# Between scan and attention: known tiles of the first pair of heads rotated, turned and split ahead of the last tile, value gates searched before output gates, no idle matmuls

### What is the reference?

```python
def attn(feature, wq_w, wq_b, w2_w, w2_b, ln_g, ln_b):      # feature: 8 x 512 x 128, window W = 64
    q = feature @ wq_w + wq_b
    def step(buf, q_i):                                      # buf: the last 64 value rows
        ki = concat([buf, zeros(B, 1, D)])
        alpha = softmax(einsum('bwd,d->bw', q_i[:, None] * ki, w2_w) + w2_b)
        v_i = einsum('bwd,bw->bd', ki, alpha)
        return concat([buf[:, 1:], v_i[:, None]]), v_i
    _, vs = scan(step, feature[:, :W], q[:, W:])             # 448 serial steps
    v = concat([feature[:, :W], vs])
    return layer_norm(tanh(v) * feature + feature, ln_g, ln_b)

def gate(x, Wsel):                                           # top 2 of E = 8 experts, each of H = 16 heads
    s = sigmoid(einsum('bsd,hed->bhse', x, Wsel))
    return s * one_hot(top_k(s, 2)).sum(-2)

def moe_attn(x, Wq, Wk, Wv, Wo, Wsel_v, Wsel_o):             # head width 64
    q, k = rope(x @ Wq), rope(x @ Wk)                        # the first 32 of 64 columns are rotated
    v = einsum('bsd,bhse,hedp->bhsp', x, gate(x, Wsel_v), Wv)
    att = softmax(q @ k.T / 8)
    return einsum('bhsp,bhse,hepd->bsd', att @ v, gate(x, Wsel_o), Wo)

def ffn(src):
    src = ln(src + moe_attn(src), ln1_g, ln1_b)
    return ln(src + relu(src @ W1 + b1) @ W2 + b2, ln2_g, ln2_b)

x = x + attn(ln(x), ...)
x = x + ffn(ln(x), ...)
```

### What was edited?

The last known tile of the first pair (tile 2) is rotated on its own, between `x2n` and the split of the last tile. The three known tiles are then turned and split into high and low parts while the last tile is on its way (`known_turned`, `known_high`, `known_low`), and only the last tile of 128 tokens is rotated, turned and split after its projection; the parts go to other PSUM banks. The search for the gates' two largest, one pass over 256 columns for value and output gates together, becomes two searches of 128 columns: that of the values goes ahead of the first slot, that of the outputs into slots 1 and 2. The first value product comes ahead of slot 0; the low parts of the second head and the second value product go to slot 0, after `smax`. Twelve matmuls that only kept TensorE busy (`keep_clock(12)`) are removed ahead of the turning of `x2n`, two stay.

```diff
 LAST_TOKENS = slice(KNOWN * P, S)
+KNOWN_TOKENS = slice(0, KNOWN * P)
 TILES_OF_TOKENS = P // TILE
...
         qk_sb = sb("qk_sb", [P, ST, 4, PD])
-        rot2 = sb("rot2", [P, 2, 4, NROT])
+        rotations = sb("rotations", [P, 2, 4, NROT])
         sq = sb("sq", [P, 2, S], F32R)
...
             v_mm qk_mm qk_read vm_ready v_ready qk_ready qk_transposed qk_high kh_cleared kh_ready qk_low
+            first_mm first_ready first_read
+            known_turned known_high known_low
             s_mm s_max s_exp p_transposed pT_ready o_mm u_ready u_transposed uT_sb uT_low wo_split sum_inverted y_mm yT_ready z_transposed
...
 
-            return bank[3 if (n, head) == (0, 1) else 6]
+            return bank[{(0, 0): 1, (0, 1): 3}.get((n, head), 6)]
+
+        def turned_of(n, head, part):
+
+            return bank[5 if head else 0][:, 0:P] if (n, part) == (0, LAST_TOKENS) else head_bank(n, head)[:, part]
 
...
 
+            def known_high_parts(head):
+                act.wait_ge(s["known_turned"], head + 1)
+                qa, ka = halves[head], halves[1 - head]
+                turned = turned_of(0, head, KNOWN_TOKENS)
+                nc.scalar.mul(sq[qa, head, KNOWN_TOKENS], turned[qa, :], PD ** -0.5)
+                nc.scalar.copy(sk[ka, head, KNOWN_TOKENS], turned[ka, :]).then_inc(s["known_high"], 1)
+
             def high_parts(n, head):
+                part = LAST_TOKENS if n == 0 else slice(0, S)
                 act.wait_ge(s["qk_transposed"], 2 * n + head + 1)
                 qa, ka = halves[head], halves[1 - head]
-                turned = head_bank(n, head)
-                nc.scalar.mul(sq[qa, head, :], turned[qa, :], PD ** -0.5)
-                nc.scalar.copy(sk[ka, head, :], turned[ka, :]).then_inc(s["qk_high"], 1)
+                turned = turned_of(n, head, part)
+                nc.scalar.mul(sq[qa, head, part], turned[qa, :], PD ** -0.5)
+                nc.scalar.copy(sk[ka, head, part], turned[ka, :]).then_inc(s["qk_high"], 1)
 
...
             act.wait_ge(s["x2_transposed"], 1)
-            nc.scalar.copy(XTn[:, LAST_TOKENS], bank[3][:, 0:P]).then_inc(s["xtn_ready"], 1)
+            nc.scalar.copy(XTn[:, LAST_TOKENS], bank[0][:, 0:P]).then_inc(s["xtn_ready"], 1)
             act.wait_ge(s["xtn_ready"], 1)
...
             nc.scalar.activation(gates, bank[5][:, 0:G * E], ACT.Exp, scale=-1.0).then_inc(s["e_gate"], 1)
+            known_high_parts(0)
             act.wait_ge(s["e_held"], 1)
...
             nc.scalar.activation(gates, gates, ACT.Exp, scale=-1.0).then_inc(s["e_gate"], 1)
-            for head in range(2):
-                high_parts(0, head)
-                keys_again(0, head)
+            high_parts(0, 0)
+            keys_again(0, 0)
+            known_high_parts(1)
+            high_parts(0, 1)
+            keys_again(0, 1)
             for hp in range(PAIRS):
...
                 dve.wait_ge(s["qk_mm"], b * (PAIRS * 2) + hp * 2 + part + 1)
-                x = bank[5 if (hp, part) == (0, 0) else 6][:].rearrange("p (t a r) -> p t a r", t=2, a=4)
-                o = qk_sb[:, 2 * part:2 * part + 2, :, :]
-                hr = NROT // 2
                 if part == 0:
...
                 dve.wait_ge(s["qk_ready"], b * (PAIRS * 2) + hp * 2 + part)
+                begin = 2 * part if (hp, part) != (0, 1) else KNOWN
+                rotated(bank[5 if (hp, part) == (0, 0) else 6], begin, 2 * part + 2, s["qk_read"], s["qk_ready"])
+
+            def rotated(bank_, begin, end, read, ready):
+
+                n = end - begin
+                x = bank_[:].rearrange("p (t a r) -> p t a r", t=2, a=4)[:, begin % 2:begin % 2 + n, :, :]
+                o = qk_sb[:, begin:end, :, :]
+                rot2 = rotations[:, begin % 2:begin % 2 + n, :, :]
+                hr = NROT // 2
 
                 def table(t, a, z):
-                    return t[:, 2 * part:2 * part + 2, a:z].unsqueeze(2).to_broadcast([P, 2, 4, z - a])
+                    return t[:, begin:end, a:z].unsqueeze(2).to_broadcast([P, n, 4, z - a])
 
...
                 done(nc.vector.tensor_tensor(rot2[:, :, :, hr:], x[:, :, :, 0:hr], table(sin_t, hr, NROT), ALU.mult))
-                nc.vector.tensor_copy(o[:, :, :, NROT:], x[:, :, :, NROT:]).then_inc(s["qk_read"], 1)
-                nc.vector.tensor_tensor(o[:, :, :, 0:NROT], o[:, :, :, 0:NROT], rot2[:], ALU.add).then_inc(s["qk_ready"], 1)
+                nc.vector.tensor_copy(o[:, :, :, NROT:], x[:, :, :, NROT:]).then_inc(read, 1)
+                nc.vector.tensor_tensor(o[:, :, :, 0:NROT], o[:, :, :, 0:NROT], rot2, ALU.add).then_inc(ready, 1)
 
...
 
-            def low_parts(n, head):
+            def low_parts_of(n, head, part):
 
-                m = 2 * n + head
                 qa, ka = halves[head], halves[1 - head]
-                dve.wait_ge(s["qk_high"], m + 1)
-                turned = head_bank(n, head)
-                nc.vector.scalar_tensor_tensor(sq[ka, head, :], turned[qa, :], PD ** -0.5,
-                                               sq[qa, head, :].bitcast(F32), ALU.mult, ALU.subtract)
-                nc.vector.tensor_tensor(sk[qa, head, :], turned[ka, :], sk[ka, head, :].bitcast(F32), ALU.subtract)\
-                    .then_inc(s["qk_low"], 1)
+                turned = turned_of(n, head, part)
+                nc.vector.scalar_tensor_tensor(sq[ka, head, part], turned[qa, :], PD ** -0.5,
+                                               sq[qa, head, part].bitcast(F32), ALU.mult, ALU.subtract)
+                return nc.vector.tensor_tensor(sk[qa, head, part], turned[ka, :], sk[ka, head, part].bitcast(F32),
+                                               ALU.subtract)
+
+            def known_low_parts(head):
+
+                dve.wait_ge(s["known_high"], head + 1)
+                low_parts_of(0, head, KNOWN_TOKENS).then_inc(s["known_low"], 1)
+
+            def low_parts(n, head):
+
+                dve.wait_ge(s["qk_high"], 2 * n + head + 1)
+                low_parts_of(n, head, LAST_TOKENS if n == 0 else slice(0, S)).then_inc(s["qk_low"], 1)
 
...
 
-            largest_g = gmax[:].unsqueeze(2).to_broadcast([P, G, E])
-
-
-            def largest_of(x):
-                done(nc.vector.tensor_reduce(gmax[:], x, AX, ALU.max))
-
-            def where_largest(x):
-                done(nc.vector.tensor_tensor(candidates_g, x, largest_g, ALU.is_equal))
-                done(nc.vector.tensor_tensor(candidates_g, candidates_g, rank_g, ALU.mult))
-                largest_of(candidates_g)
-
             def hold_gates():
...
 
-            def first_choice():
-                dve.wait_ge(s["e_gate"], 3)
-                largest_of(gates_g)
-                where_largest(gates_g)
-                done(nc.vector.tensor_tensor(chosen_g, largest_g, rank_g, ALU.is_equal))
-                done(nc.vector.scalar_tensor_tensor(others, chosen, -4.0, gates, ALU.mult, ALU.add))
-
-            def second_largest():
-                largest_of(others_g)
-                where_largest(others_g)
+            def search(i):
 
-            def second_choice():
-                done(nc.vector.tensor_tensor(candidates_g, largest_g, rank_g, ALU.is_equal))
-                done(nc.vector.tensor_tensor(chosen, chosen, candidates, ALU.add))
-                done(nc.vector.tensor_tensor(gv[:, KNOWN, :], chosen[:, 0:H * E], gates[:, 0:H * E], ALU.mult))
+                part, heads = slice(i * H * E, (i + 1) * H * E), slice(i * H, (i + 1) * H)
+                here = [x[:, part] for x in (gates, candidates, chosen, others)]
+                gates_h, candidates_h, chosen_h, others_h = here
+                gates_g, candidates_g, chosen_g, others_g = (grouped(x) for x in here)
+                largest_g = gmax[:, heads].unsqueeze(2).to_broadcast([P, H, E])
+                rank_g = rank[:].unsqueeze(1).to_broadcast([P, H, E])
+
+                def largest_of(x):
+                    done(nc.vector.tensor_reduce(gmax[:, heads], x, AX, ALU.max))
+
+                def where_largest(x):
+                    largest_of(x)
+                    done(nc.vector.tensor_tensor(candidates_g, x, largest_g, ALU.is_equal))
+                    done(nc.vector.tensor_tensor(candidates_g, candidates_g, rank_g, ALU.mult))
+                    largest_of(candidates_g)
+
+                def first():
+                    where_largest(gates_g)
+                    done(nc.vector.tensor_tensor(chosen_g, largest_g, rank_g, ALU.is_equal))
+                    done(nc.vector.scalar_tensor_tensor(others_h, chosen_h, -4.0, gates_h, ALU.mult, ALU.add))
+
+                def second():
+                    where_largest(others_g)
+                    done(nc.vector.tensor_tensor(candidates_g, largest_g, rank_g, ALU.is_equal))
+                    done(nc.vector.tensor_tensor(chosen_h, chosen_h, candidates_h, ALU.add))
+                    return nc.vector.tensor_tensor((gv, go)[i][:, KNOWN, :], chosen_h, gates_h, ALU.mult)
 
-            def output_gates():
```

(91 more changed lines are left out.)

### Where does the old version spend its time?

One profiled execution on the slowest core, in us unless ns is written; L12 is line 12 of the kernel. 1 busy time (PEld: TensorE's weight loads), 2 busy tenths in 40 slices (PEclk: granted clock), 3 DMA queues, 4 the chain that ended last, 5 costly groups with the idle time before them and its releaser, 6 DMA issues.

```text
span 712.8 us, 18188 instructions; the slowest of 8 cores (710.6 to 712.9 us)
## 1 busy us (share of the span) xinstructions
PE 596.5 (84%) x3997; PEld 477.9 (67%) x3997; DVE 645.4 (91%) x5456; ACT 516.2 (72%) x2194; POOL 311.5 (44%) x590
## 2 busy tenths in 40 slices
PE   4466657899986789997679999779999999999996
PEld 2344445666654566665456666658999999999986
DVE  2799999999999999999999999789888888888866
ACT  2788888788887888888778888446576676675742
POOL 1454453667664266666426666425304214215001
PEclk9999999999999999999999999979999999999998
DMA  4122217000000000000000000000000000000000
GB/s 108 32 75 75 61 30 252 1 3 2 1 2 1 3 1 2 2 2 2 2 0 2 2 2 2 1 1 1 2 1 1 2 1 1 1 2 2 1 2 16
DMA packets 5819, 12.53 MB, mean 18 GB/s; under 512 B 976, under 2 KB 2640, under 8 KB 5584
## 3 DMA queue, kind: packets, MB, share of 16 engines
q1 hardware_dynamic: 5712, 11.37, 5.8%
HBM read 11.10 MB, written 0.26 MB: 16 GB/s over the span
## 4 chain that ended last, share of the span: by engine, by line
DVE 55%; PE 37%; POOL 3%; issue 2%; ACT 2%; DMA 1%; POOLq 0%; DVEq 0%; ACTq 0%
DVE terms L1009 10%; PE bank L1279 9%; DVE terms L976 9%; DVE bank L986 8%; PE bank L1585 8%; DVE k_scores L1001 7%; PE bank L1612 6%; DVE terms L989 6%; DVE terms L996 5%; DVE coeffs L1014 4%; PE bank L1625 2%; PE bank L1626 2%; PE bank L1392 2%; PE bank L1539 2%; PE bank L1443 2%
## 5 line engine op out<-in xcount | busy, mean ns | idle before, releaser
L1372 PE MATMUL bank<-base_scores,raw 32*32 32x31 f32 (+15 forms) x896 | 131.2, 230 | 85.0 <-DVE raw L996 69.4
L1372 PEld LDWEIGHTS bank<-base_scores,raw 32*32 32x32 f32 x896 | 79.2, 135 | 157.8 <-DVE raw L996 141.3
L714 ACT ACTIVATE bank<-k_scores,shift 32x32 f32<-32x32 f32 x448 | 140.0, 313 | 53.2 <-DVE k_scores L1001 38.9
L723 ACT ACTIVATE k_scores<-bank,coeffs 32x31 f32<-32x31 f32 (+1 forms) x448 | 121.4, 271 | 16.2 <-PE bank L1372 5.9
L1009 DVE CUSTOM_DVE_ANT_0 terms<-k_scores,bank 32x32 f32<-32x32 f32 x446 | 113.5, 254 | 1.6 <-ACT k_scores L723 0.4
L1001 DVE SCALAR_TENSOR_TENSOR k_scores<-bank,score,shift 32x1 f32<-32x1 f32 x447 | 91.0, 204 | 0.0
L976 DVE CUSTOM_DVE_ANT_0 terms<-k_scores,bank 32x32 f32<-32x32 f32 x447 | 88.7, 198 | 0.0
L989 DVE CUSTOM_DVE_ANT_0 terms<-k_scores,bank 32x32 f32<-32x32 f32 x447 | 80.2, 179 | 0.0
L450 POOL TENSOR_TENSOR vm<-vm 128x256 f32<-128x256 f32 (+1 forms) x32 | 19.1, 597 | 132.3 <-DVE vm L1112 131.0
L996 DVE CUSTOM_DVE_ANT_0 terms<-coeffs,bank 32x32 f32<-32x32 f32 x448 | 76.3, 170 | 0.0
L865 ACT COPY pT<-bank 128x512 f32<-128x512 f32 x64 | 37.4, 585 | 53.6 <-PE bank L1279 53.3
(11 more groups left out here) (254 smaller groups left out, 1729.1 us busy)
## 6 DMA issues: line engine op xcount, KB each, us to landing
wraw<-in_wsplit SPq DMA_DIRECT2D x21, 256.0 KB, 2.8
wo<-in_wo SPq DMA_DIRECT2D x1, 4096.0 KB, 17.3
rows<-in_rows SPq DMA_DIRECT2D x1, 320.0 KB, 4.9
xs<-in_x SPq DMA_DIRECT2D x1, 256.0 KB, 3.6
w<-in_w SPq DMA_DIRECT2D x1, 256.0 KB, 5.8
out<-probs SPq DMA_DIRECT2D x2, 128.0 KB, 1.8
attn_rows<-in_attn_rows SPq DMA_DIRECT2D x1, 128.0 KB, 4.6
wsel<-in_wsel SPq DMA_DIRECT2D x1, 128.0 KB, 4.7
```

Source lines behind the costliest of these rows:

```text
L714: nc.scalar.activation(by_slot(e_row[n % 2]), row(m, u), ACT.Exp, bias=shift[:, n % 2:n % 2 + 1], scale=-1.0, accum_out=z_row[n % 2]).then ...
L723: nc.scalar.activation(key_block(m)[:, u, after(u):], column_bank[:, 0:ROWS - after(u)], ACT.Identity, scale=coeffs[:, m % 2, 1, c:c + 1]) ...
L1372: nc.tensor.matmul(column_bank[:, 0:ROWS - after(u)], raw[:, n % 4, 0:1].to_broadcast([KEYS, KEYS]), base_scores[:, m % 2, after(u):ROWS], ...
```

### What were the times without the change?

| | before |
|---|---|
| time, median of 3 runs | 714.61 us (714.29 to 714.68) |
| span of the profiled execution | 712.8 us (cores 710.6 to 712.9) |
| TensorE matmul busy | 596.5 us (84%) |
| VectorE busy | 645.4 us (91%) |
| ScalarE busy | 516.2 us (72%) |
| GpSimd busy | 311.5 us (44%) |
| chain that ended last | VectorE 55%, TensorE 37%, GpSimd 3%, issue 2%, ScalarE 2% |

### What was expected?

VectorE's program order was taken to bound from the last rotation to the first u_sb: -1.4 -0.5 +2.2 +0.6 +1.9 -1.2 = +1.6 us there, most reaching the end. Forecast 716.1 us, range 713.4 to 717.8.

### What happened to the run time?

The kernel now needs 1.2% more time.

| | before | after |
|---|---|---|
| time, median | 714.56 us (714.29 to 714.68) | 723.08 us (722.58 to 723.65) |
| ratio | | 1.0119 (95% interval 1.0105 to 1.0134) |
| span of the profiled execution | 712.8 us | 721.1 us (cores 719.1 to 721.1) |
| VectorE busy | 645.4 us | 652.8 us |
| TensorE matmul busy | 596.5 us | 598.1 us |

The change made the kernel 8.5 us slower. VectorE's busy time grew by 7.4 us, with only 21 instructions more (5477 for 5456): the sums of the profile page already hint that some of VectorE's operations became longer, as the search's operations were halved in size and only 21 were added.

A forecast was written before the change was run, and what follows sets the result against it.

The forecast's parts named there:

- 26 search operations of 128 columns: Gates' search before the first u_sb: 26 operations of about 0.32 us, 8.3 us for 6.1 before.
- TensorE's clock rise a little later: Behind the first u_sb: a later clock rise could add as much as the 0.1 to 0.5 us that may be absorbed.
- The gain ahead of the projection: Ahead of the last projection: x2n turned without waiting behind idle matmuls, last rotation near 464.5 us for 465.90, -1.4 us.
- The first scores: Start of the pair's slots: TensorE's first scores start some 2.4 us earlier, though the first u_sb comes 1.6 later.
- The second value product in slot 0: Slot 0, ahead of the second smax: VectorE waits for the product's matmuls and idles about 1.9 us.
- the cost of more operations: Gates' search: splitting 13 operations of 256 columns into 26 of 128 adds 2.2 us.
- the halved rotation: Last tile's rotation, ahead of the first u_sb: half as many columns, -0.5 us.
- the low parts: VectorE before the first u_sb: splitting low parts into known and last tile adds about 0.6 us in four pairs of operations.
- the old one that vanished: Ahead of the third value product: an old VectorE idle time of 1.26 us mostly vanishes, -1.2 us.

### Why the time was forecast 7 us too low

The forecast was 716.1 us, at most 717.8; 723.08 was measured. It had the direction, and it had the place where the time is set: VectorE's program order between the last rotation and the first gated output (u_sb), with nothing behind it to catch up. The size failed.

**The main cause.** The search of the output gates was moved from a stretch where GpSimd was idle to one where GpSimd adds up the last tile's values and splits the output weights. VectorE's operations with two SBUF inputs did not end there until GpSimd's had: 1.04 to 1.31 us for 0.29. With only GpSimd's splits for two heads kept off the search, the time fell from 723.1 to 719.6 us and four operations from 1.05, 1.31, 1.04 and 1.30 us to 0.29 each. With all the same operations done where GpSimd was idle (and the second value product, which by itself changed nothing, back in slot 1), the kernel took 717.3 us (0.3% over before, for 1.2%). The Trainium skill states the mechanism ("SBUF — State Buffer", section "Who interferes with whom"): an instruction of VectorE with two SBUF inputs contends with one of GpSimd that reads SBUF; the ports that they share are an exclusive lock, and the order of issue decides who is blocked. The traces agree: VectorE's operation had started just after GpSimd's and ended 0.14 to 0.16 us behind it each time, and the reductions, with one input, kept 0.28 us beside the same GpSimd work.

**The step that failed: 26 search operations of 128 columns at 0.32 us each, 8.3 us.** The 13 of the values did cost that. The 13 of the outputs took 3.84 us for the first six (478.29 to 482.13) and 4.68 for the other seven (483.40 to 488.08), 8.52 in all, where 4.2 were counted: 4.3 us missing, some 3.5 of them beside the splits and 0.8 beside the value additions. The forecast took the price of an operation from a place where GpSimd was idle and used it at a place where it was not. The timeline of the kernel before held the warning: GpSimd ran splits and value additions from 480.8 us on, and the addition that ends a rotation (`qk_sb<-qk_sb,rot`) took 0.66 us beside them, for 0.41 where GpSimd was idle:

```profile
467.09 0.41 DVE L1091 TENSOR_TENSOR qk_sb<-qk_sb,rot 128x256 f32<-128x256 f32 x1
...
480.78 1.04 POOL L401 TENSOR_TENSOR whi<-wo,zeros 128x512 fp32r<-128x512 f32 x1
481.90 1.28 POOL L610 TENSOR_TENSOR wlo<-wo,whi 128x512 fp32r<-128x512 f32 x1
483.13 1.28 POOL L450 TENSOR_TENSOR vm<-vm 128x256 f32<-128x256 f32 x2
...
484.04 0.66 DVE L1091 TENSOR_TENSOR qk_sb<-qk_sb,rot 128x256 f32<-128x256 f32 x1
```

**The step that was missing: the clock.** The forecast let TensorE's clock rise a little later, as something that might cancel what is absorbed; it had no term for a second fall. Measured, TensorE waited 3.80 us for the first u_sb, its clock fell a second time, and the granted clock from 490 to 495 us was 0.61, where it had been 1.00. With matmuls of no use put into that wait, seven of eight cores kept the clock there and ended some 2 us earlier (716.9 to 718.4 us for 719.1 to 721.1). The Trainium skill ("TensorE: Matmul & The Clock Gate", section "What's actually happening") says that the throttled state is the default and that activity releases it; the trace agrees, with half clock behind the wait (0.61 from 490 to 495 us) and full clock again once TensorE had been busy without a gap (1.00 from 495 to 500). So the lateness of VectorE alone was too low a price: 6.3 us at the first u_sb became 8.5 at the end. With GpSimd's splits for two heads kept off the search, 2.8 us at u_sb became 5.0 on the slowest core, and there the cores separate the two: after equal waits of 2.1 us for an equally late u_sb, two cores kept full clock and took 715.2 us, two fell to half clock and took 717.3 and 717.8. Where the clock stayed whole, the two agreed: 2.5 us at u_sb and 2.2 at the end with the search done where GpSimd was idle.

**The gain ahead of the projection: 1.4 us forecast, 0.75 measured.** x2n, the normalised last tile, was turned at once, as said. But the removed matmuls had kept TensorE busy until its clock rose: without them a matmul of the last projection took 0.41 us for 0.28, so the last rotation came 3.77 us after the start of x2n where it had been 4.52. With them put back, x2n was turned 1.8 us later and the last rotation came only 0.7 us later, and the time did not change measurably (723.2 us). The first scores, forecast 2.4 us earlier, came 1.6 us earlier (8.71 us behind the start of x2n for 10.31), which moved nothing behind them, as VectorE set the pace.

**The second value product in slot 0: an idle time of 1.9 us forecast, 1.53 measured, and taking half of it away gained nothing.** With the product moved back behind the second smax, the idle time fell to 0.80 us and the time stayed (723.0 us for 723.1). The search behind it came earlier and ran under GpSimd's value additions, whose place had not moved. Whether that idle time would count in a kernel without the collisions was not tried.

**Right in kind:** the cost of more operations. The forecast had 2.2 us for splitting the search in two. The kernel with 26 operations of 128 columns, all away from GpSimd, took 2.6 us more by the ratios than one with 12 of 256 and two of 128 (the forecast's text said 13, its sum of 6.1 us used 12); 2.3 us of that are the steps themselves. The second of these kernels took 714.0 us, 0.9992 (0.9983 to 1.0002) of before. So the early tiles and the removed matmuls without the split search made no difference that can be told from none.

**The sum as measured,** in us at the first u_sb on the slowest core, counted from the start of x2n: -0.75 ahead of the last rotation, +4.3 for the collisions, and some +2.8 for the other terms together, 6.3 in all; then 2.2 between there and the end, of which the second fall of the clock accounts for about 2. VectorE's timeline splits the 2.8: -0.4 for the halved rotation (1.10 us for 1.52), +2.3 for the greater number of search operations, +0.7 for the low parts (3.52 for 2.84), +1.5 for the new idle time, -1.3 for the old one that vanished, where the forecast had -0.5, +2.2, +0.6, +1.9 and -1.2. This is read from the trace; no run took these terms away one by one.

### What carries over to other kernels?

Before moving VectorE work to another place in the order, look at what GpSimd does at that place, and price each operation with two SBUF inputs at the length of the GpSimd operation that it would meet; operations that read one input, or one from PSUM, kept their length here (in the kernel before, a low part made from PSUM and SBUF took 0.69 us beside GpSimd's value additions and 0.68 without). Let the row for a price come from a place with the same neighbours, not only from the same shape. And when a change makes TensorE wait some microseconds in a stretch that it bounds, count the work at half clock behind the wait as a term of its own.

### What did the runs show of the hardware?

- A VectorE operation of 0.29 us took up to 1.31 us beside a GpSimd operation of 1.27, while its neighbour with one input took 0.28. Halving an operation from 256 to 128 columns saved 30% of its step, not half: 0.455 us to 0.325 from start to start.
- Sixteen matmuls that lasted 2.07 to 3.33 us, put at the start of a wait of some 4 us, kept the clock on seven of eight cores and not on the eighth, in one execution of one program. After waits of 2.08 to 2.10 us without such matmuls, behind the same matmuls at full clock, two cores kept the clock and two lost it. Cores differ in when the clock changes.
- The record of the granted clock was not to be relied on in one stretch. From 456 to 466 us the changed kernel's trace says 1.00, but its matmuls took 0.41 us at 464.73, as matmuls of the same shape did at 458.57 in the run with the idle matmuls back, whose record says 0.50 there. The length of a matmul of known shape is the better witness.
